# Two groups of weight casts made to wait for the input load, in an eight-core transformer layer kernel

## What was changed

The issue of the `awb` casts, and of the `sgsu` cast with all the ffn casts behind it in GpSimd's program, waits until the eight chunks of x have landed (`dxin` at 16 x 8). The `awq` and `awo` casts are issued at the start as before. GpSimd reaches the barrier only behind its last issue.

```diff
@@ emit_load @@
+        xin_done = ("dxin", 16 * CC)
         if need_attn:
             fam = {"aqm": "awq", "aqr": "awq", "akm": "awq", "akr": "awq",
                    "avT": "awq", "aoT": "awo", "bqT": "awb", "bkT": "awb",
                    "bvT": "awb", "boT": "awb"}
             for n in scw:
-                cast_mat[n] = k.dma("g", scw[n],
-                                    ap[n].rearrange("a p c j -> a p (c j)"), fam[n])
+                k.dma("g", scw[n], ap[n].rearrange("a p c j -> a p (c j)"),
+                      fam[n], waits=[xin_done] if fam[n] == "awb" else [])
             for n in scw:
                 cast_mat[n] = k.tok(fam[n])
         if need_ffn:
-            k.dma("g", sc["sgsu"], ap["sgsu"], "fcst")
+            k.dma("g", sc["sgsu"], ap["sgsu"], "fcst", waits=[xin_done])
             k.dma("g", sc["sd"], ap["sd"], "fcst")
```

## The computation

```python
x = x + attn_a(layernorm(x), w_q, w_k, w_v, w_o)      # 16 heads of 64, RoPE, softmax, then causal mask
x = x + ffn(layernorm(x), router, gate, up, down, shared...)   # 16 experts top-4, plus a shared expert
x = x + attn_b(layernorm(x), Wq, Wk, Wv, Wo)          # sliding window of 256, causal
x = x + ffn(layernorm(x), ...)                        # the same ffn weights again
```

## Baseline

| what | before |
|---|---|
| time, median of 3 | 5763.44 us (5760.94 to 5778.51) |
| profiled execution | 5767.39 us; span of its slowest core (6) 5765.6 us |
| span of the eight cores | 5739.5 to 5765.6 us |
| TensorE busy | 3991.6 us (69%) |
| DMA share 0 to 560 us | 0.98 to 1.03 in every stretch |
| DMA share 580 to 600 us, 600 to 640 us | 0.11, 0.00 |
| wait of SyncE for the last chunk of x | from 7.27 to 281.06 us |
| wait for the identity, then the barrier | to 320.6 us |
| layernorm on VectorE and ScalarE | 321 to about 416 us |
| transfers of the casts' queue / of the other queue, 0 to 320 us | 89.7% / 10.6% of the DMA engines |

### Profiler output for the unedited kernel

The page is one execution under the profiler, slowest core; times in us unless marked ns, Lnnn a source line. Parts: engine busy times, 40 slices in busy tenths (PEclk is TensorE's granted clock), DMA queues, the critical chain, the costliest instruction groups (busy, mean ns, idle before and its releaser), DMA issues.

```text
span 5765.6 us, 48992 instructions; the slowest of 8 cores (5739.5 to 5765.6 us)
## 1 busy us (share of the span) xinstructions
PE 3991.6 (69%) x17358; PEld 1574.6 (27%) x17616; DVE 1829.7 (32%) x2863; ACT 1218.6 (21%) x1494; POOL 10.0 (0%) x23
## 2 busy tenths in 40 slices
PE   0010777777776737898989875666664689898988
PEld 0000322222222213333434332222221234343433
DVE  0040433344333362212121235555555321212121
ACT  0010144443445321010010112333322110101010
POOL 0000000000000000000000000000000000000000
PEclk9965888888888868999989887888877899898999
DMA  9999000000000002333334320000000223332334
GB/s 132 123 116 112 21 10 10 10 10 10 1 2 1 15 20 103 109 135 117 132 110 139 117 88 6 11 7 12 3 8 28 88 96 142 117 134 100 139 112 166
DMA packets 73065, 404.65 MB, mean 70 GB/s; under 512 B 8416, under 2 KB 9056, under 8 KB 44416
## 3 DMA queue, kind: packets, MB, share of 16 engines
q1 hardware_dynamic: 70480, 342.72, 17.2%
q0 software_dynamic: 2352, 58.79, 9.2%
HBM read 451.87 MB, written 67.11 MB: 90 GB/s over the span
## 4 chain that ended last, share of the span: by engine, by line
PE 59%; DVE 17%; another core or an unknown queue 8%; issue 6%; ACT 6%; DMA 2%; DVEq 0%; SPq 0%; ACTq 0%; POOLq 0%
PE PPa L1141 10%; PE PPb L1148 8%; PE P L1192 8%; ACT ebuf L745 5%; PE P L1181 4%; PE P L540 4%; PE PPa L1105 3%; PE PPb L1112 3%; PE P L795 3%; DVE nacc L596 2%; DMA sgsu<-sgsu_bf 2%; PE P L645 2%; DVE dinv L846 2%; PE P L551 2%
## 5 line engine op out<-in xcount | busy, mean ns | idle before, releaser
L1141 PE MATMUL PPa<-xn,eg 128*128 128x512 bf16 x2040 | 586.6, 439 | 0.3 <-issue 0.2
L1148 PE MATMUL PPb<-xn,eg 128*128 128x512 bf16 x1972 | 515.3, 401 | 5.7 <-issue 1.9
L745 ACT ACTIVATE ebuf<-PPa,bias_sb 128x1024 bf16<-128x1024 f32 x344 | 382.4, 1111 | 632.7 <-PE PPa L730 632.6
L1155 DVE TENSOR_TENSOR t2b<-silu_t,PPb 128x512 bf16<-128x512 bf16 x256 | 176.2, 688 | 918.7 <-PE PPb L1148 914.7
L1192 PE MATMUL P<-hh,dw 128*128 128x512 bf16 x2004 | 449.5, 379 | 2.3
L540 PE MATMUL P<-xn,w 128*128 128x512 bf16 x972 | 267.9, 419 | 264.4 <-DMA w<-aqr_bf 169.0
L745 ACT ACTIVATE ebuf<-PPb,bias_sb 128x1024 bf16<-128x1024 f32 x344 | 381.9, 1110 | 101.7 <-PE PPb L730 92.2
L1153 ACT ACTIVATE silu_t<-PPa 128x512 bf16<-128x512 f32 x256 | 152.9, 597 | 1139.1 <-PE PPa L1141 1115.4
L795 PE MATMUL P<-ebuf,zv 128*66 128x512 bf16 x480 | 206.0, 429 | 145.3 <-DVE aout L868 73.1
L1148 PEld LDWEIGHTS PPb<-xn,eg 128*128 128x128 bf16 x2048 | 216.1, 106 | 294.8 <-issue 94.6
L1141 PEld LDWEIGHTS PPa<-xn,eg 128*128 128x128 bf16 x2048 | 208.8, 107 | 292.6 <-issue 120.9
(11 more groups left out here) (158 smaller groups left out, 4120.7 us busy)
## 6 DMA issues: line engine op xcount, KB each, us to landing
eg<-expgu_bf SPq DMA_DIRECT2D x128, 1024.0 KB, 4.8
sgsu<-sgsu_bf SPq DMA_DIRECT2D x128, 512.0 KB, 3.4
dw<-dwcc_bf SPq DMA_DIRECT2D x64, 1024.0 KB, 6.9
sd<-sd_bf SPq DMA_DIRECT2D x64, 512.0 KB, 4.4
expgu_bf<-expgu POOLq DMA_DIRECT2D x4, 4096.0 KB, 431.7
x<-xin SPq DMA_DIRECT2D x8, 1024.0 KB, 133.8
sgsu_bf<-sgsu POOLq DMA_DIRECT2D x1, 8192.0 KB, 294.3
dwcc_bf<-dwcc POOLq DMA_DIRECT2D x1, 8192.0 KB, 568.9
```

The source lines that it names most:

```text
L745: e.activation(dst, src, AF.Exp, bias=bias_ap[:, 0:1], scale=0.125),
L1141: e.matmul(P[pp][:], eg_sl[sl][:, (h2 * 8 + ccx) * 128:(h2 * 8 + ccx) * 128 + 128], sb["xn"][:, ccx * S + q0:ccx * S + q0 + QCA], start=(c ...
L1148: e.matmul(P[2 + pp][:], eg_sl[sl][:, 2048 + (h2 * 8 + ccx) * 128:2048 + (h2 * 8 + ccx) * 128 + 128], sb["xn"][:, ccx * S + q0:ccx * S + q ...
L1155: tm = k.prd("v", 2 + pp, lambda e, pp=pp: e.tensor_mul(t2b[pp][:], silu_t[pp][:], P[2 + pp][:]), waits=[ts, t2_free[pp]])
```

## Measured

Change in run time: -1.2%.

| what | before | after |
|---|---|---|
| lowest run | 5756.16 us | 5695.34 us |
| undisturbed runs | seven, 5756.16 to 5808.18 us, median 5769.18 | three: 5695.34, 5705.52, 5712.59 us |
| ratio after / before | | 0.9878, 95% interval 0.9822 to 0.9934 |
| profiled execution, span of its slowest core (6) | 5767.39 us, 5765.6 us | 5712.59 us, 5711.0 us |
| core spans | 5739.5 to 5765.6 us | 5677.2 to 5711.0 us |

Nine of the twelve executions of the changed kernel, and three of the ten of the one before, had one die at a lower clock and ran some 2 to 6% longer; they are left out of every ratio and range here. The changed kernel is about 1.2% faster by the ratio of the undisturbed runs, and 0.95% (54.6 us) by the two profiled spans, which lies inside the interval.

The account below looks back on a forecast made before the run. It took the first 580 us as bound by full DMA engines. With the casts ending at 590 us, chunk 1's first unit and everything behind it move 57 us earlier: 5763 - 57 = 5706 us, range 5680 to 5730 us.

Parts of the forecast that it names:

- x alone is fast: Before the barrier: the last four chunks of x go alone, about 5 us each, barrier opening near 165 instead of 320.6 us.
- The rival: Late x chunks keep 34 us without casts; x complete at 275 us, kernel about 5830 us; chance of slower 0.04.
- 34 to 40 us for any transfer beside casts: Behind the barrier: eight SyncE transfers at this pace, whatever their size, put akr of chunk 0 at about 460 us.
- The cap by the casts' end: At chunk 1's first unit: its slices land when casts end, so it begins near 590 instead of 647.55 us.
- The 10 us of poorer overlap: At the casts' end: x running alone delays it about 10 us, from 578.6 to 590 us.

## Review

### Why the prediction was right

It said 5706 us, 57 us less than before, in a range of 5680 to 5730. The undisturbed runs took 5695.3, 5705.5 and 5712.6 us, 0.9878 of before (0.9822 to 0.9934); the two profiled spans differ by 54.6 us. The mechanism was right. That the number came so close is partly luck: one term had no working behind it, and two misses cancelled on the way.

**The main cause.** x and the casts of weights share the same DMA engines. With two groups of casts held back until x is in, x lands at 146 us instead of 281, the barrier opens at 150.5 us instead of 320.6, and the first projection of chunk 0 starts 174.9 us earlier. Only 59 us of that reach the start of chunk 1, because the held casts then run beside the next transfers, all bytes still have to be moved, and the weight slices of chunk 1 do not all get through before the casts end (578.6 us before, 587.8 after). TensorE waits 48.9 us for them, at a place where it had not waited. The lead of 57 us is then carried unchanged through the later layernorms.

**x alone is fast: right, and faster than said.** The last four chunks of x were to come alone at 5 us each and the barrier to open near 165 us. About 3.4 chunks were left when the first casts ended; they took 12.4 us together, 3.7 each, and the barrier opened at 150.5. The rival, that x would keep its 34 us per chunk without casts beside it and the kernel end slower, near 5830 us, fell with that.

**34 to 40 us for any transfer beside casts: right at its upper end.** Eight transfers behind the barrier took 472.9 - 150.5 = 322 us, 40.3 us each; the prediction had reckoned about 37 and came to 460 us for akr of chunk 0, where 472.9 was measured. Its 34 us was an average over all eight chunks of x before the change, and the first of them had come almost free of the casts: in the first 26 us SyncE's queue got a whole transfer ahead, and from there on a chunk took 38.9 us. The barrier 15 us too late and the transfers 3 us too quick cancelled in part. Neither enters the sum, since the end of the casts, and not this path, set the start of chunk 1.

**The cap by the casts' end: right.** The prediction put the end at 590 us and the first unit of chunk 1 there too; measured were 587.8 and 588.54. That this end is the cause, and not a coincidence with the pace of the slices, was argued in the prediction and is shown by a run: with only the last cast (dwcc, 83 us) moved behind the second chunk's V, chunk 0's waits stayed, the wait before chunk 1 went, and the span was 5650.0 us. With all held casts behind the nine slices of chunks 0 and 1, x landing as early as with the change, the kernel took 5461 us: those 250 us had been lost to constants and slices queued among casts.

**The 10 us of poorer overlap: close, by luck.** The prediction gave no working for this term, which decides the sum. By its own times the casts' queue would have stood empty for about 25 us, from 135 to 160. Measured, it was empty for 12.4 us, and the casts ended 9.2 us later than before. Had x needed the time that was foreseen for it, the end would probably have come later than 590 us; no run shows that.

**What the prediction left out.** The cap is one of two paths. When only the ffn casts waited for x, x came 76 us later than with the change and the casts ended at 581 us, but chunk 0's own slices and projections lasted until 625 us, and the span was 5736.1 us. That half of the change alone gains 0.44% (0.11 to 0.78%), the whole 1.2%.

**Small rest.** Of the 59.0 us at the start of chunk 1, 57 are left at the second layernorm, and 54.6 at the end of the span; the cores of the same run differ by 34 us, and the last 2 us are within that. What makes this spread was not looked into.

### What to carry to other kernels

Holding back background transfers gains only until the next thing that shares their DMA engines is wanted. Find that one in the trace, and let the background wait for it too. Here the held casts, issued when x was in, gained 57 us; issued 18 us later, behind the nine slices of 256 KB, they gained about 300 us. Issued behind the four constants, 9 us later, they gained nearly as much (5464.9 us in one execution), since six of the slices came before the casts slowed the queue.

When two queues share the DMA engines packet by packet, count packets, not bytes: beside the casts, a transfer of 64 KB cost as much (40.4 us) as one of 1 MB (38.9 us). A lead at the first wait can shrink at each later one: here it was 174.9 us at the first projection, 107.0 at the k half and 59.0 at chunk 1, and only the last was kept.

### What was not expected of the hardware

Without casts, the queue of SyncE was far quicker than the 4.2 us from issue to landing that is the median of the aqm slices in the kernel before suggests: 13 transfers of 128 rows, issued one after the other from 146.9 us on, had all landed by 164.2 us, 1.3 us each against 40 us beside casts, a factor of 30. The DMA view of the kernel whose casts wait for the slices, 146 to 160 us:

```profile
q1 hardware_dynamic: 1326, 2.93, 73.4%
...
csA<-csA SPq DMA_DIRECT2D x1, 512.0 KB, 4.8
...
w<-akr_bf SPq DMA_DIRECT2D x2, 256.0 KB, 9.1
```

And in 400 us of the changed kernel in which both queues always had work, their packets differed by one in 1441, where their bytes stood 13 to 1.
